# Butterfly weights of a hybrid layer: low stages as dense tiles made by GpSimd, folding spread differently over the first batch

### Which function is being tuned?

```python
def butterfly(y, weights, dim):          # 10 stages over dim = 1024
    for stage in range(weights.shape[0]):
        s = 2 ** stage
        nb = dim // (2 * s)
        yr = y.reshape(*lead, nb, 2, s)
        a, b = yr[..., 0, :], yr[..., 1, :]
        w = weights[stage].reshape(nb, s, 2, 2)
        na = w[..., 0, 0] * a + w[..., 0, 1] * b
        nb2 = w[..., 1, 0] * a + w[..., 1, 1] * b
        y = jnp.stack([na, nb2], axis=-2).reshape(*lead, dim)
    return y
...
    h = jnp.einsum('bsd,dh->bsh', x, W_exp) + b_exp
    h = butterfly(h, up_weights, D_HIDDEN)
    h = jax.nn.gelu(h + up_bias, approximate=False)
    h = butterfly(h, down_weights, D_HIDDEN)
    y = jnp.einsum('bsh,hd->bsd', h, W_con) + b_con
    return y + down_bias
```

### Which lines change?

The low stages are no longer multiplied by TensorE. The host lays out, for each direction, a table of weight factors (rows 128, 8 x 254 columns), and GpSimd multiplies them up in 6 elementwise steps of 32 to 1,024 columns per direction, each broadcasting the partial product of the step before ("low"). The steps "mat" and "prod" are gone, and the operands of "fin" are slices of the finished tiles. The upward weight is folded first: its "low" steps stand behind the first mix, its "fin" behind the projection "wa". The high steps (upward, then downward) are shared out over projections and scan levels, and none between blends. The downward "low" steps stand behind "ga"; "tw" stands behind a norm and behind the gated outputs, the downward "fin" behind "clear_maxes". Five small loads that GpSimd issues move from behind the second norm to behind the downward "low" steps, the x tile is loaded first, and the table of twiddles, now only of the high stages, has a tile of its own. In each batch the blends are reordered: one, then the two remaining x5 matmul steps, then three.

```diff
-    o += halves(1) + [("roundq", 1, "all"), ("S", 0, "b"), ("xl", 1)] + x5["A"] + [("turn", 0)] + blends["A"]
-    o += mixed["B"]
+    o += halves(1) + [("roundq", 1, "all"), ("S", 0, "b"), ("xl", 1)] + x5["A"] + [("turn", 0)] + blend((1, 0))
+    o += x5["B"] + blend((1, 1), (2, 0), (2, 1))
...
 def woven(main, extra):
...
-    lead, tail = 4, 14
-    share = [0.0 if i < lead or i >= len(main) - tail or main[i - 1][1] == "x5" else 0.5 if s[1] == "A" and s[2] >= SMALL else 1.0
-             for i, s in enumerate(main)]
+    share = [{"k": 1.0, "v": 1.0, "ga": 1.0, "w": 1.0, "g": 1.0, "r": 1.0, "A": 1.0, "kt": 0.5}.get(s[1], 0.0)
+             for s in main]
...
+def folded_into(main):
+
+    def behind(o, step, new):
+        at = o.index(step) + 1
+        return o[:at] + new + o[at:]
+
+    start, end = main.index((0, "wa")) + 1, main.index((0, "s", 0))
+    ups = high_steps("hu") + [(0, "upb")]
+    o = main[:start] + [(0, "fin", 2), (0, "fin", 3)] + woven(main[start:end], ups + high_steps("hd")) + main[end:]
+    for step, new in (((0, "mix0"), low_steps("up")), ((0, "ga", 1), low_steps("down")),
+                      ((0, "s", 2), [(0, "biases")]), ((0, "norm", "N", 1), [(0, "tw", 0), (0, "tw", 1)]),
+                      ((0, "ogt", NC - 1), [(0, "tw", 2), (0, "tw", 3)]),
+                      ((0, "clear_maxes"), [(0, "fin", 0), (0, "fin", 1)])):
+        o = behind(o, step, new)
     return o
...
+            def low_products(kind, i):
+
+                table, base = (low_up_in, 0) if kind == "up" else (low_down_in, LOW - 1)
+                if i == 0:
+                    pool.wait_ge(*loaded(table))
+                if base + i > 0:
+                    pool.wait_ge(low_ready.h, base + i)
+                n = 2 << i
+                before = factors[kind][:, 0:2 * NF] if i == 0 else low_partial(kind, i - 1)
+                new = factors[kind][:, NF * (2 * n - 2):NF * (4 * n - 2)]
+                if kind == "down":
+                    both = "p (m two) -> p m two"
+                    a = before.unsqueeze(2).to_broadcast([P, NF * n, 2])
+                    shape = {"two": 2}
+                else:
+                    both = "p (t two n) -> p t two n"
+                    a = before.rearrange("p (t n) -> p t n", n=n).unsqueeze(2).to_broadcast([P, NF, 2, n])
+                    shape = {"two": 2, "n": n}
+                nc.gpsimd.tensor_tensor(low_partial(kind, i).rearrange(both, **shape), a, new.rearrange(both, **shape),
+                                        ALU.mult).then_inc(*one(low_ready))
...
-                    if b == 0 and at == ["A", 1]:
-                        late_loads()
...
+                elif kind == "low":
+                    low_products(*at)
+                    if at == ["down", LOW - 2]:
+                        late_loads()
...
-                pe.wait_ge(prod_ready.h, prod_number(g, LOW - 1) + 1)
+                pe.wait_ge(low_ready.h, (LOW - 1) * (2 if g < 2 else 1))
                 if g < 2:
-                    pe.wait_ge(high_ready.h, N_HIGH)
+                    pe.wait_ge(high_ready.h, 2 * N_HIGH)
                 elif g == 2:
                     pe.wait_ge(*loaded(up_in))
                 for j in range(NCHAIN):
                     t = NCHAIN * (g % 2) + j
-                    lhs = product(g, LOW - 1)[:, j, :]
+                    lhs = low_mats["down" if g < 2 else "up"][:, t * P:(t + 1) * P]
```

More of the change, by code:

```diff
@@ L41 @@
 LOW = 7
+FACTORS = NF * ((2 << LOW) - 2)
 LEVELS = [0, 1, 2, 4, 8, 16, 32, 64]
@@ L153, in ahead_of, with high_steps, low_steps @@
             or step[0] in ("norm", "zt") and step[1] == "A")
[L156 to L176, removed]
+def high_steps(kind):
+    return [(0, kind, i, t) for i in range(STAGES - LOW) for t in range(NF)]
+def low_steps(kind):
+    return [(0, "low", kind, i) for i in range(LOW - 1)]
 def woven(main, extra):
-    lead, tail = 4, 14
-    share = [0.0 if i < lead or i >= len(main) - tail or main[i - 1][1] == "x5" else 0.5 if s[1] == "A" and s[2] >= SMALL else 1.0
-             for i, s in enumerate(main)]
+    share = [{"k": 1.0, "v": 1.0, "ga": 1.0, "w": 1.0, "g": 1.0, "r": 1.0, "A": 1.0, "kt": 0.5}.get(s[1], 0.0)
+             for s in main]
     o, done, at = [], 0.0, 0
@@ L187, in woven @@
         upto = round(len(extra) * done / sum(share))
-        o += extra[at:upto] + [step]
+        o += [step] + extra[at:upto]
         at = upto
+    return o
+def folded_into(main):
[10 more added lines that the diff above has]
+        o = behind(o, step, new)
     return o
@@ L197, in whole_program @@
     until = first.index((0, "zt", "F", 0))
-    o = woven(ahead + first[0:until], butterfly_steps()) + first[until:] + attention_steps(0, 1 if B > 1 else None)
+    o = folded_into(ahead + first[0:until]) + first[until:] + attention_steps(0, 1 if B > 1 else None)
     for b in range(1, B):
@@ L231, in psum_keys @@
         return [(b, kind, *at, g) for g in range(HG)]
-    if kind == "prod" or kind == "tw":
+    if kind == "tw":
         return [step]
@@ L311, in hybrid_kernel @@
         rope = sb("rope", [P, 2, T])
+        twiddles = sb("high_twiddles", [P, 3, 2, NF, STAGES - LOW])
         xzb = sb("x_z_xb", [P, 3, NT, D])
@@ L519, in copied @@
                 "wo": lambda t: (y2_ready, t + 1),
-                "prod": lambda g, k: (prod_ready, prod_number(g, k) + 1),
-                "fin": lambda g, j: (fin_ready, 2 * g + j + 1 if g < 2 else 4 + NCHAIN * (g - 2) + j + 1),
+                "fin": lambda g, j: (fin_ready, 2 * NCHAIN + 2 * g + j + 1 if g < 2 else NCHAIN * (g - 2) + j + 1),
                 "tw": lambda n: (wup_ready, n + 1),
@@ L538, in hybrid_kernel @@
         mlp_w_in = sem("mlp_weights_loaded")
-        diag_ready = sem("diagonals_ready")
-        mat_ready = sem("stage_matrices_ready")
-        prod_ready = sem("stage_product_copied")
+        low_down_in = sem("low_stage_factors_down_loaded")
+        low_up_in = sem("low_stage_factors_up_loaded")
+        low_ready = sem("low_stage_products")
         tmp_ready = sem("high_stage_scaled")
@@ L555, in hybrid_kernel @@
         w_raw = w_mlp[:, 0:NF * UW].rearrange("p (t n) -> p t n", t=NF)
[L556 to L559, removed]
+        factors = {"down": w_attn[:, :, :, :].rearrange("p i c d -> p (i c d)")[:, 0:FACTORS],
+                   "up": w_mlp[:, NF * UW:NF * UW + FACTORS]}
+        low_mats = {"down": big[:, 12:14, :].rearrange("p a t -> p (a t)"),
+                    "up": big[:, 14:16, :].rearrange("p a t -> p (a t)")}
+        partial = maxes[:, :, :, :].rearrange("p a t k -> p (a t k)")
         xz = xzb[:, :, :, :].rearrange("p a t d -> p (a t d)")
@@ L563, in hybrid_kernel, with low_partial @@
         w_con = vaug[:, 0:NF * D].rearrange("p (t n) -> p t n", t=NF)
[L564 to L586, removed]
+        def low_partial(kind, i):
+            if i == LOW - 2:
+                return low_mats[kind]
+            n = NF << i + 2
+            return partial[:, n - 4 * NF:2 * n - 4 * NF]
         high_stages = {"hd": [(w_con, w_mid), (w_mid, w_con), (w_con, w_mid)],
@@ L596, in high_stage @@
             if kind == "hd":
-                return src, dst, D, 1, 2, STAGES - 1 - i, 0
-            return src, dst, UW, 0, 1, LOW + i, N_HIGH
+                return src, dst, D, 1, 2, STAGES - LOW - 1 - i, N_HIGH
+            return src, dst, UW, 0, 1, i, 0
         def col(name, i=0):
@@ L612, in hybrid_kernel @@
         sync_loads = [
+            (xa[:, :, :], dflt["x"].rearrange("b (t p) d -> b p t d", p=P)[0], x_in),
             (cols[:, :], dflt["cols"], cols_in), (ident[:, :], dflt["ident"], cols_in),
-            (xa[:, :, :], dflt["x"].rearrange("b (t p) d -> b p t d", p=P)[0], x_in),
             (w1[:, :, :], chunked(dflt["w1"]), head_w_in), (w2a[:, :], dflt["w2"][0:P, :], head_w_in),
             (w2b[RMIX:2 * RMIX, :], dflt["w2"][P:P + RMIX, :], head_w_in),
-            (twiddles, dflt["bw"], twiddles_in), (perm, dflt["perm"], twiddles_in),
+            (factors["up"], dflt["low_up"], low_up_in),
             (wwa[:, :, :], chunked(dflt["wwa"]), proj_w_in), (wk[:, :, :], chunked(dflt["wk"]), proj_w_in),
-            (w_con, dflt["w_con"].rearrange("(t p) n -> p t n", p=P), down_in),
+            (w_raw, dflt["w_exp_t"].rearrange("(t p) n -> p t n", p=P), up_in),
+            (twiddles[:, :, :, :, :], dflt["bw"], twiddles_in),
             (wv[:, :, :], chunked(dflt["wv"]), proj_w_in), (wga[:, :, :], chunked(dflt["wga"]), proj_w_in),
             (wwb[:, :], dflt["wwb"], mixer_w_in), (wgb[:, :], dflt["wgb"], mixer_w_in),
+            (factors["down"], dflt["low_down"], low_down_in),
             (wr[:, :, :], chunked(dflt["wr"]), mixer_w_in), (wo[:, :, :], chunked(dflt["wo"]), mixer_w_in),
+            (w_con, dflt["w_con"].rearrange("(t p) n -> p t n", p=P), down_in),
             (masks[:, :].bitcast(U16), dflt["masks"], masks_in),
-            (w_raw, dflt["w_exp_t"].rearrange("(t p) n -> p t n", p=P), up_in),
         ]
@@ L648, in _ @@
```

(66 more changed lines are left out.)

### Where does the old version spend its time?

One profiled execution on the slowest core, in us unless ns is written; L12 is line 12 of the kernel. 1 busy time (PEld: TensorE's weight loads), 2 busy tenths in 40 slices (PEclk: granted clock), 3 DMA queues, 4 the chain that ended last, 5 costly groups with the idle time before them and its releaser, 6 DMA issues.

```text
span 1860.8 us, 38841 instructions
## 1 busy us (share of the span) xinstructions
PE 1734.3 (93%) x16212; PEld 1247.2 (67%) x16212; DVE 993.0 (53%) x2093; ACT 764.4 (41%) x1574; POOL 660.6 (36%) x832
## 2 busy tenths in 40 slices
PE   4866899999999999999999999999999999999888
PEld 2546645886468845887568855797458864788457
DVE  5775365636565365635655365744666365743531
ACT  4852345233552246233452245333462335423441
POOL 3242233523353332633353232733344232632110
PEclk8977999999999999999999999999999999999799
DMA  4001000000000000000000000000000000000000
GB/s 150 12 25 46 12 1 13 2 1 23 12 3 1 20 4 13 3 1 24 12 3 2 12 12 13 3 1 23 12 2 3 1 23 1 3 1 12 1 1 12
DMA packets 20236, 24.14 MB, mean 13 GB/s; under 512 B 960, under 2 KB 18912, under 8 KB 20064
## 3 DMA queue, kind: packets, MB, share of 16 engines
q1 hardware_dynamic: 19728, 20.62, 3.4%
q0 software_dynamic: 336, 1.05, 0.2%
HBM read 17.47 MB, written 4.19 MB: 12 GB/s over the span
## 4 chain that ended last, share of the span: by engine, by line
PE 74%; DVE 8%; ACT 5%; POOL 4%; issue 3%; POOLq 0%; DVEq 0%; ACTq 0%
PE ring L1473 17%; PE ring L1488 17%; PE ring L1449 5%; PE ring L1629 5%; PE ring L1459 5%; PE attn_out L1649 4%; PE ring L1587 3%; PE ring L1609 3%; PE ring L1612 2%; PE ring L1527 2%; PE ring L1632 2%; PE ring L1497 2%; PE ring L1441 2%; PE ring L1563 2%; POOL big L736 1%
## 5 line engine op out<-in xcount | busy, mean ns | idle before, releaser
L1234 DVE TENSOR_REDUCE maxes<-ring 128x2 f32<-128x1024 f32 (+7 forms) x294 | 198.1, 731 | 91.9 <-PE ring L1612 91.1
L684 POOL TENSOR_TENSOR rstd<-mean_var,eps_and_power 128x2 f32<-128x2 f32 x96 | 19.3, 201 | 496.2 <-DVE mean_var L1076 496.2
L1488 PE MATMUL ring<-w_down,big 128*128 128x256 f32 x768 | 172.4, 380 | 0.0
L736 POOL TENSOR_TENSOR big<-big,decay_blocks 128x256 f32<-128x256 f32 x192 | 142.7, 772 | 53.0 <-issue 45.2
L1488 PEld LDWEIGHTS ring<-w_down,big 128*128 128x128 f32 x768 | 144.5, 190 | 18.5
L707 POOL TENSOR_TENSOR mix<-mix,z_t 128x512 f32<-128x512 f32 x80 | 86.9, 1112 | 152.6 <-DVE mix L1123 152.6
L1167 DVE TENSOR_TENSOR big<-big,decay_blocks 128x256 f32<-128x256 f32 x192 | 135.1, 729 | 1.0
L1629 PE MATMUL ring<-big 32*128 32x512 f32 (+3 forms) x1024 | 123.3, 476 | 3.4 <-issue 1.7
L1473 PE MATMUL ring<-maxes,w_mlp 128*128 128x256 f32 x512 | 123.3, 397 | 0.0
L918 ACT ACTIVATE big<-ring,up_bias 128x256 f32<-128x256 f32 x192 | 80.5, 470 | 98.7 <-PE ring L1473 98.7
L1473 PE MATMUL ring<-maxes,w_up 128*128 128x256 f32 x512 | 115.9, 381 | 0.7 <-ACT maxes L860 0.7
(11 more groups left out here) (192 smaller groups left out, 3506.0 us busy)
## 6 DMA issues: line engine op xcount, KB each, us to landing
x_in<-in_x SPq DMA_DIRECT2D x8, 512.0 KB, 3.9
out<-x_z_xb SPq DMA_DIRECT2D x8, 512.0 KB, 2.9
delta<-in_x SPq DMA_DIRECT2D x7, 512.0 KB, 3.9
w_mlp<-in_wm SPq DMA_DIRECT2D x2, 1024.0 KB, 6.3
w_mlp<-in_w_exp_t SPq DMA_DIRECT2D x1, 1028.0 KB, 13.3
v_ones<-in_w_con SPq DMA_DIRECT2D x1, 1024.0 KB, 8.9
w_k<-in_wk SPq DMA_DIRECT2D x1, 512.0 KB, 6.2
w_r<-in_wr SPq DMA_DIRECT2D x1, 512.0 KB, 10.0
```

Source lines behind the costliest of these rows:

```text
L736: nc.gpsimd.tensor_tensor(kv, kv, dv.unsqueeze(2).to_broadcast([P, T // (2 * s), s]), ALU.mult).then_inc(*one(kg_level))
L1234: nc.vector.tensor_reduce(maxes[:, t % 2, qt, 32 * gs[0] + row:32 * gs[-1] + row + 1:32], banks[:, first:last, lo:hi], AX_X, ALU.max).then ...
L1488: ins = mm(ps[:, a * D:(a + 1) * D], gelu(tag, m)[:, tok:tok + P], wd[:, m, :], start=(m == 0), stop=(m == NF - 1))
```

### How fast was the old version?

| | before |
|---|---|
| measured, median of three | 1865.98 us |
| profiled execution, its own time | 1862.59 us |
| its span | 1860.8 us |
| TensorE busy | 1734.3 us (93%) |
| VectorE, ScalarE, GpSimd busy | 993.0, 764.4, 660.6 us |
| TensorE busy, 0 to 160 us, slices of 20 us | 2.32, 13.09, 18.81, 15.42, 18.07, 14.43, 8.34, 15.77 us |
| granted clock in those slices | 1.00, 0.86, 0.88, 1.00, 0.91, 0.91, 0.50, 0.65 |
| ScalarE diagonals, 112 | 35.2 us |
| VectorE stage matrices, 112 | 16.3 + 16.3 + 5.7 us |
| VectorE high steps, 48, mean of one | 0.58 to 0.71 us |
| DMA, 0 to 20 us | 282 GB/s |

### Did it help?

Faster: a run takes 1.4% less time than it did.

The changed kernel takes 1843.1 us (median of four, 1836.73 to 1844.29) against 1865.51 us: a ratio of 0.9858, with a 95% interval of 0.9813 to 0.9902. The profiled execution is the fastest of the four (1836.73 us, span 1834.9 us), so its gain over the profiled execution before (1862.59 us) is 26 us, some 4 us more than the 22.4 us of the medians.

The account below looks back on a forecast made before the run. The prediction took batch 0's head as the limit, with TensorE, VectorE and ScalarE all on its path. Gains of 32 - 3 + 10 + 2 = 41 us from 1866 gave 1825 us, range 1810 to 1843.

Parts of the forecast that it names:

- the reordered blends of the later batches: Batches after the first: TensorE busy 194.47 of 200 us, waits small, so the new blend order was given no effect.
- The first matmuls of the mixer: Head of batch 0: TensorE was to start near 16 us instead of 20.91, 5 us earlier.
- the six multiplies of a chain: GpSimd in the head: about 6 us, an estimate, fitting between the differences and the first mix.
- The decay projection: Head of batch 0: was to come near 29 us instead of 38.64, 10 us earlier.
- The sum for the head: Batch 0: 32 from earlier levels, minus 3 for their growth, plus 10 before state matmuls, plus 2 at first pause: 41 us.
- The scan levels: Batch 0: to start near 73 us instead of 104.80, 32 earlier, then grow by 3 from 24 downward high steps.
- Between the levels and the state matmuls: Batch 0: of about 12 us of wait and transposes there, 10 were to move into pauses of the norms.
- The rival: Slower case, 1883 us: GpSimd multiplies 25 more, TensorE waits 21, blend order 12; slower by over 1% given 0.02.
- Its last part: Every batch, within the slower case: the new blend order adds 1.5 us each, 12 us in all.

### Why the prediction came out on the right side, with twice the measured gain

The forecast was 1825 us, 41 us faster, with a range from 1810 to 1843; the measured time is 1843.1 us, 22 us faster. The main cause of the gain is the shorter first batch: with the former order of the blends put back and all else of the change left in, the kernel takes 1824.8 us, 40.7 us less than before. The main cause of the shortfall is the new order of the blends (the steps of VectorE and GpSimd that make the mixer's inputs): alone, in the old kernel, it makes 1865.4 into 1881.7 us, and in the changed kernel it makes 1824.8 into 1843.1.

**The step that failed: the reordered blends of the later batches were given nothing.** It was argued from TensorE being busy 194.47 of 200 us in a steady stretch: there was hardly any wait for the order to change. The direct effect is indeed the smaller part. The first weighted scores of the attention go into four banks of TensorE's output memory; the fourth is one that a blend reads, that blend moved from second to third place, and the last two of eight score matmuls now wait 0.20 us. They also lose their overlap with the others, so the step takes 2.94 instead of 2.28 us, 0.66 us more in each batch.

What was not thought of is TensorE's clock. This score step stands in a stretch of matmuls on 32 rows, and in the profile of the changed kernel the granted clock fell from 1.00 to 0.50, that is from 2.4 to 1.2 GHz, right behind it in all six batches from 1 to 6; in the kernel before it fell there in two of these six. Four matmuls that take 1.97 us at full clock then took 3.23. In these two profiles a batch at a mean clock of 1.00 takes 211.4 to 212.1 us and one at 0.98 takes 214.4 to 217.6. The mean rose from 212.7 to 215.6, 17 us in six batches; by estimate some 14 of them are the clock (27 us more of half speed) and 4 the longer step.

With two full matmuls of 128 rows put among these matmuls on 32 rows the clock stayed at 1.00 there in all six batches and the kernel took 1827.4 us, 15.7 us less with more work; the same two matmuls put elsewhere gave 1849.3. So the place counts, though not alone: elsewhere, too, the added time made the falls rarer (four of six batches). What tips the clock in a single batch was not found. The old order fell in two of six batches without the wait of 0.20 us, and the new order in the old kernel held the clock in one of six with it. The added matmuls removed the wait and broke up the stretch of 32 rows at once, so the two are not told apart.

The Trainium skill, "TensorE: Matmul & The Clock Gate", section "What's actually happening", says that "the default state is throttled, and activity releases the throttle". The profile of the changed kernel agrees as far as the release goes: at 0.50 TensorE was busy 3.00 of 3.00 us, and the clock was back at 1.00 behind it. The fall came although TensorE was counted busy for 3.72 of the 4.00 us before it, so the busy time of the profile gave no warning.

**The head, step by step.** The first matmuls of the mixer were forecast near 16 and came at 15.56; the six multiplies of a chain were estimated at about 6 us and took 6.5, with 2.25 us to spare before the first blend on GpSimd. The decay projection was put near 29 and came at 25.18: the first four blends, with no matrix rounds between them, followed each other on VectorE without a gap (2.93 us, against 9.1 us from 30.34 to 39.48 before).

The sum for the head was 32 - 3 + 10 + 2 = 41, and it came near by luck, because errors of 8, 6, 3 and 6 us in part cancelled. The scan levels were put near 73 (32 us earlier) and came at 64.43, 40 earlier. They were to grow by 3 us by the downward high steps among them, but shrank by 3: from their start to the next transposes they took 37.4 us instead of 40.5. VectorE was busy 35.4 of these 37.4 us, so it is likely to set their pace. Between the levels and the state matmuls 10 us were to go, and 7 went (3.2 us are left of 9.9). So the state matmuls start at 105.03 instead of 155.26, 50 us earlier, but the gated outputs come only 44.4 us earlier: 6 us that the sum did not have were lost between (19.4 us instead of 13.6). This stretch now holds the attention bias, a wait for it, and transposes of the folded weight, in part at half the clock (0.55 on average from 110 to 115 us). That execution was also the lucky one of four: in three other runs with the same steps up to there the gated outputs came 38 to 40 us earlier.

**Which engine carried it.** The forecast put TensorE, VectorE and ScalarE on the path together. Giving TensorE 24 groups of products back cost 21 us; giving VectorE and ScalarE 28 rounds of operations back cost 28. So both were on the path. The two sum to 49 us against 40.7 gained, which suggests that they overlapped in the kernel before; that was not shown.

**The rival** (multiplies on GpSimd three times as long, 1883 us) did not come: the largest took 2.34 us, as an addition of the same size did. Its last part, a loss of 1.5 us in each batch by the order of the blends, did come, with 2.0 to 2.3 us (16.2 and 18.3 us over eight batches); it was named only as part of the worst case, with no mechanism.

### What carries over to other kernels?

Before a reordering is given nothing because TensorE is full, read the granted clock at the place that it touches: here a step that grew by 0.66 us cost 2 to 3 us per batch, most of it through the clock. Read the clock per repetition of the loop, too. Batches with the same matmul count took 211.4 us at a mean clock of 1.00 and 215.4 us at 0.98, while TensorE's idle time was 5.0 and 5.2 us. When added work is a test, price it from its own rows: the two matmuls cost 14 us where 7 were assumed, and that hid some 8 us that the clock gave back. And when a change has a large one-off part and a small part that repeats, time the repeated part alone: it was worth 18 us against the other's 41.

### What did the hardware show that was not expected?

More work made the kernel faster: two full matmuls per batch, some 2 us by the starts of the rows, brought 1843.1 down to 1827.4 us. And a high step on VectorE, 0.48 us by itself, took 1.82 us while GpSimd ran a multiply of 1,024 columns; VectorE's timeline, with GpSimd's under it:

```profile
55.78 0.48 DVE L1268 SCALAR_TENSOR_TENSOR x_z_xb<-w_mlp,high_twiddles,x_z_xb 128x257 f32<-128x257 f32 x1 [1.02 <-ACT x_z_xb L972]
...
61.08 1.82 DVE L1268 SCALAR_TENSOR_TENSOR w_mlp<-x_z_xb,high_twiddles 128x257 f32<-128x257 f32 x1 [1.15 <-ACT x_z_xb L972]
```

```profile
60.73 1.89 POOL L711 TENSOR_TENSOR decay_blocks<-decay 128x1024 f32<-128x1024 f32 x1 [4.40 <-ACT decay L888]
```

The high step began 0.35 us behind GpSimd's multiply and ended 0.28 us behind its end. The Trainium skill, "SBUF — State Buffer", section "SBUF: two separate sides", has VectorE operations with two SBUF inputs and GpSimd operations that read SBUF take one port pair in turns, each for a whole instruction; these two rows agree. In the levels, where high steps stand beside GpSimd's work, their mean was 0.66 to 0.70 us.
